# Reading the shares of two experts with two transfers in place of one, in a two-layer decoder kernel

## The chip, the cores and the metric

The kernel runs on one core of a Trainium2 chip. The metric is device time in microseconds (us) of one execution; less is better. The core's engines are TensorE (PE; PEld is its weight load), VectorE (DVE), ScalarE (ACT), GpSimd (POOL) and SyncE (SP), each with an instruction stream of its own, and 16 DMA engines that move data between HBM and SBUF.

## The reference

A decoder of two layers over 32 sequences of 128 tokens with 128 channels. Each layer adds an attention, a cross attention and a feed-forward block to x. All but the last block are as usual and the change leaves them alone. The last one is a mixture of 64 experts of width 64, of which each token uses 6, and a shared expert of width 128:

```python
def _moe_forward(hidden_states, gate_w, gate_bias, eg_w, eu_w, ed_w, sg_w, su_w, sd_w):
    x = hidden_states.reshape(-1, H)
    shared = silu(x @ sg_w.T) * (x @ su_w.T) @ sd_w.T
    scores = sigmoid(x @ gate_w.T) + gate_bias
    ...                       # the best 4 of 8 groups of experts, then the best 6 experts
    topk_w = topk_w / (topk_w.sum(axis=-1, keepdims=True) + 1e-08)
    comb = zeros((T, E)).at[arange(T)[:, None], topk_i].add(topk_w)
    h = silu(einsum('th,eih->eti', x, eg_w)) * einsum('th,eih->eti', x, eu_w)
    routed = einsum('eti,ehi,te->th', h, ed_w, comb)
    return (shared + routed).reshape(B, S, H)
```

The row comb[:, e], one number for each token, is called the shares of expert e below.

## The kernel before, in words

The 4096 tokens are eight groups of 512. For groups 0 and 7 all 64 experts are computed for all tokens ("dense"), and for groups 1 to 6 only the chosen ones ("sparse").

*Dense units.* A unit k takes two experts for one group: units 0 to 31 are group 0, units 40 to 71 group 7. Units 32 to 39 between them are the shared expert of the eight groups. In a dense unit PE multiplies the tokens with the gate and up weights of two experts, 2 x 64 hidden rows on 128 partitions and 512 tokens in the free dimension (`unit_in`, lines 2072 and 2073); ACT takes the silu (line 2275); DVE makes the product (`unit_product`, line 2532), and then multiplies the 128 x 512 tile by the shares, line 2539. In units 0 to 7 POOL does this multiply instead, line 2699. PE then multiplies with the down weights (`unit_out`, line 2095). The order on each engine is written out by hand. On PE it is `unit_in(k + 1)`, routing work, `unit_out(k - 1)`; the hidden tile m.h and the banks have two buffers, so the product of unit k waits for `unit_out(k - 2)`. On DVE it is product, multiply by the shares, then routing work (first group) or a "combine" at the units that `combine_step` lists (last group).

*The shares.* For the multiply, partition i of the tile needs the shares of expert 2p in rows 0 to 63 and of expert 2p + 1 in rows 64 to 127. The shares are turned on PE, copied by ACT and saved to a tensor in HBM, `share_rows` (2 groups, 64 experts, 512 tokens; `save_shares`, line 2739). SP then reads them back for each unit (`load_shares`, line 2749): the two rows of an expert pair, each repeated over 64 partitions, into one of four slots. The slots are memory of other tiles, so in the profile the same transfer goes by the names xr, xf and sgs_a. The read of unit k is issued once the multiply of unit k - 4 is done (`wait_shared`), and the multiply waits for the read (`wait_shares_in`, line 1989), through one semaphore for each slot.

*Sparse rounds.* Between unit 39 and unit 41 lie 34 rounds, in two chunks of 17. POOL scatters the tokens of groups 1 to 6 into lists by expert in HBM (`slots_in`, line 2706, 144 writes of 128 rows); SP loads tiles of 1024 rows from there (line 2758, tile xr), PE transposes them (line 2110) and runs them through the experts (lines 2124, 2131, 2142), and SP stores the results (line 2765). POOL gathers them back for each block of 128 tokens, six reads a block (line 2718), and DVE adds the six with their weights (`combine`, line 2523). Gathers of a chunk start when all of its results are stored, and have four buffers.

*SP's queue* is in program order: the 32 reads of the first group; the loads and stores of the rounds, with the reads of units 40 to 43 issued in round 5; then the reads of units 44 to 71 with the stores of finished groups between them.

Of the kernel before, what the change touches and what calls it, by code (L numbers as in the profile page):

```python
# [40 lines left out]
def wait(engine, semaphore, value):  # L41

    if isinstance(semaphore, Count):
        semaphore, value = semaphore.semaphore, value + semaphore.before
    if not isinstance(value, int) or value > 0:
        engine.wait_ge(semaphore, value)
# [1815 lines left out]
F = 64  # L1862
# [33 lines left out]
SHARE_SLOTS = 4  # L1896
# [7 lines left out]
def dense_before(k):  # L1904

    return min(k, SHARED_FROM) + max(0, k - LAST_FROM)


def place_of(k):

    return (DENSE[0], k) if k < SHARED_FROM else (DENSE[1], k - LAST_FROM)


def added_before(k):

    return (k >= SHARED_FROM) + min(max(0, k - SHARED_FROM), G) + (k >= UNITS)
# [5 lines left out]
def combine_step(n):  # L1922

    if n < GB * 3:
        return LAST_FROM + n - ROUND_COMBINES
    return min(LAST_FROM + 7 + 13 * (n - GB * 3) // 5, UNITS + 1)
# [7 lines left out]
def shares_of(m, k):  # L1934

    return m.share_slots[k >= LAST_FROM][dense_before(k) % SHARE_SLOTS]
# [7 lines left out]
class ExpertSemaphores:  # L1944
# [44 lines left out]
    def wait_shares_in(self, engine, k):  # L1989

        d = dense_before(k)
        wait(engine, self.shares_in[d % SHARE_SLOTS], 16 * (d // SHARE_SLOTS) + 16)

    def wait_shared(self, engine, k):

# [738 lines left out]
def moe_sync(sp, m, s, cross, out, x_view):  # L2734

    def save_shares(g):
        n = DENSE.index(g)
        wait(sp, s.shares_s, n + 1)
        sp.dma_start(m.share_rows[n], m.turned_shares[n]).then_inc(s.shares_out.semaphore, 16)

    def load_shares(k):
        g, p = place_of(k)
        n = DENSE.index(g)
        if p == 0:
            wait(sp, s.shares_out, 16 * n + 16)
        if p >= SHARE_SLOTS:
            s.wait_shared(sp, k - SHARE_SLOTS)
        rows = m.share_rows[n, 2 * p:2 * p + 2, :].unsqueeze(1).broadcast_to([2, F, 512])
        sp.dma_start(shares_of(m, k), rows).then_inc(s.shares_in[dense_before(k) % SHARE_SLOTS].semaphore, 16)

    def load(n):
        chunk, r = ROUNDS[n]
        if r == 0:
            groups = SPANS[chunk][1] - SPANS[chunk][0]
            sp.wait_ge(s.sent[chunk], 16 * GB * EK * groups)
        wait(sp, s.tiles_t, 2 * (n - XBUFS) + 2)
        rows = m.slots_in[chunk][SLOT_ROWS * r:SLOT_ROWS * r + SLOT_ROWS, :]
        sp.dma_start(m.xr[:, n % XBUFS, :, :], rows.rearrange("(p j) c -> p j c", j=TILES)).then_inc(s.tile_in[n % XBUFS], 16)

    def store(n):  # L2760
        chunk, r = ROUNDS[n]
        sp.wait_ge(s.low_tiles, n + 1)
        sp.wait_ge(s.high_tiles, n + 1)
        rows = m.slots_out[chunk][SLOT_ROWS * r:SLOT_ROWS * r + SLOT_ROWS, :]
        sp.dma_start(rows.rearrange("(p j) c -> p j c", j=TILES), m.yr[:, n % YBUFS, :, :]).then_inc(s.tile_out[n % YBUFS], 16)

    def store_result(first, count):
        sp.dma_start(out[first:first + count].rearrange("b t c -> t b c"), x_view[:, first:first + count, :])\
            .then_inc(m.s.stored, 16)

    def store_sparse(first, count):
        sp.wait_ge(s.combined, EK * (first + count - SPARSE[0]))
        store_result(first, count)

    save_shares(DENSE[0])
    wait(sp, cross.scores_t, NC * B)
    for k in range(SHARED_FROM):
        load_shares(k)
    s.wait_shared(sp, SHARED_FROM - 1)
    for chunk in range(len(SPANS)):  # L2780
        load(FIRST_OF[chunk])
        load(FIRST_OF[chunk] + 1)
        for n in range(FIRST_OF[chunk], LAST_OF[chunk] + 1):
            if n + 2 <= LAST_OF[chunk]:
                load(n + 2)
            if n > FIRST_OF[chunk]:
                store(n - 1)
            if n == SHARES_ROUND + 1:
                save_shares(DENSE[1])
            if n == SHARES_ROUND + 3:  # L2790
                sp.wait_ge(s.unit_out, BEFORE_ROUNDS)
                for k in range(LAST_FROM, LAST_FROM + SHARE_SLOTS):
                    load_shares(k)
        store(LAST_OF[chunk])
    sp.wait_ge(s.unit_added, added_before(LAST_FROM))
    store_result(GB * DENSE[0], GB)
    last = GB * SORTED[-1]
    left = list(SORTED[:-1])
    for k in range(LAST_FROM + SHARE_SLOTS, UNITS):
        load_shares(k)  # L2800
        if left and combine_step(GB * (left[0] - SORTED[0]) + GB - 1) + 5 <= k:
            store_sparse(GB * left.pop(0), GB)
    for g in left:
        store_sparse(GB * g, GB)
    store_sparse(last, 2)
    sp.wait_ge(s.unit_added, added_before(UNITS))
    store_result(GB * DENSE[1], GB)
    store_sparse(last + 2, 1)
    store_sparse(last + 3, 1)
# [806 lines left out]
```

## Time and profile before

| | us |
|---|---|
| median of the runs shown (2083.74, 2084.35, 2088.32) | 2084.35 |
| the profiled execution, whole | 2093.11 |
| its span, first to last instruction | 2089.9 |
| PE busy in the span | 1805.3 |
| DVE busy | 1351.9 |
| ACT busy | 1191.9 |
| POOL busy | 860.4 |

All times of rows are microseconds from the start of that span, unless marked ns. Busy time is a sum over stages with different limits: a stage is read from the waits that end last in it. The mixture of experts takes about the last 590 us.

### The profile page before, as it was taken

To read this page: it belongs to the slowest core of one execution; us is meant where nothing else is said; L and a number is where in the kernel's file an instruction comes from. 1 tells how busy PE (TensorE), PEld (TensorE's weight loads), DVE (VectorE), ACT (ScalarE), POOL (GpSimd) and SP (SyncE) were. 2 spreads that over 40 slices of the span, in tenths; PEclk is the share of its full clock that TensorE was granted. 3 is DMA by queue.
4 is the path that set the end of the run, shared out by engine and by line. 5 is a ranking of instruction groups with operands and counts; after the bars stand their busy time and mean duration, and the time that the engine had idled before them with its cause. 6 is when DMAs were issued, how large, how long until landed. Compare 5 with 4: busy or idle time off the path is not lost.

```text
span 2089.9 us, 46444 instructions
## 1 busy us (share of the span) xinstructions
PE 1805.3 (86%) x15804; PEld 1437.4 (69%) x15865; DVE 1351.9 (65%) x3935; ACT 1191.9 (57%) x2841; POOL 860.4 (41%) x1132
## 2 busy tenths in 40 slices
PE   6999999999999999985089999999976795899665
PEld 4877778888888888852077878777634375897332
DVE  4668667777666666658977787767764663465334
ACT  4676567777767767757746767777522133564110
POOL 3555544344444444300026555221057274176541
PEclk7999999999999999997599999999799897999887
DMA  6533570000000000000033444565022144575221
GB/s 180 167 112 112 183 262 2 2 2 2 2 2 2 2 2 2 2 1 1 0 104 100 128 113 127 161 185 157 24 75 95 69 147 162 194 241 191 83 79 62
DMA packets 144383, 184.60 MB, mean 88 GB/s; under 512 B 16972, under 2 KB 112396, under 8 KB 144012
## 3 DMA queue, kind: packets, MB, share of 16 engines
q1 hardware_dynamic: 128780, 157.97, 24.5%
q0 software_dynamic: 9216, 18.89, 3.0%
q10 hardware_dynamic: 6160, 4.78, 0.7%
q8 instruction: 134, 2.20, 0.5%
q14 instruction: 93, 0.76, 0.1%
HBM read 98.84 MB, written 83.00 MB: 87 GB/s over the span
## 4 chain that ended last, share of the span: by engine, by line
PE 63%; DMA 18%; DVE 7%; ACT 4%; SPq 4%; issue 3%; POOL 1%; ACTq 0%; DVEq 0%; POOLq 0%
DMA xr<-share_rows 8%; PE score_banks L285 6%; PE bank L1000 6%; DMA xf<-share_rows 6%; PE bank L1016 6%; PE score_banks L989 5%; PE bank L941 5%; PE bank L942 4%; PE bank L943 4%; PE bank L296 4%; PE score_banks L267 4%; PE score_banks L2124 2%; DMA xr<-slots_in 1%; PE bank L305 1%; PE score_banks L2142 1%
## 5 line engine op out<-in xcount | busy, mean ns | idle before, releaser
L1439 POOL TENSOR_TENSOR pw<-ew,rw 128x410 f32<-128x410 f32 x256 | 223.0, 871 | 369.6 <-DVE rw L1289 368.8
L465 ACT ACTIVATE pt<-score_banks 128x512 f32<-128x512 f32 (+1 forms) x384 | 230.0, 600 | 116.4 <-PE score_banks L285 115.7
L1153 ACT ACTIVATE ew<-score_banks,nmax 128x205 f32<-128x205 f32 x512 | 217.7, 435 | 103.2 <-DVE nmax L1282 102.0
L579 DVE TENSOR_REDUCE nmx<-score_banks 128x4 fp32r<-128x512 f32 (+1 forms) x288 | 171.6, 596 | 123.4 <-PE score_banks L267 120.4
L285 PE MATMUL score_banks<-q_pack,k_diag 128*128 128x128 f32 (+1 forms) x1536 | 240.6, 281 | 0.3
L731 POOL TENSOR_SCALAR_AFFINE_SELECT pt<-pt 128x512 f32<-128x512 f32 x256 | 165.2, 646 | 164.4 <-ACT pt L465 164.4
L285 PEld LDWEIGHTS score_banks<-q_pack,k_diag 128*128 128x128 f32 (+1 forms) x1536 | 192.2, 183 | 47.0 <-issue 37.6
L2718 POOL DMA_INDIRECT yk<-slots_out,idx x144 | 137.7, 956 | 162.7 <-DMA slots_out<-yr 60.2
L267 PE MATMUL score_banks<-k_diag,q_pack 96*128 96x512 f32 (+1 forms) x384 | 190.4, 498 | 2.8 <-DMA k_diag<-k_rows 1.5
L1162 ACT COPY pwt<-bank 128x512 f32<-128x512 f32 x256 | 150.3, 587 | 47.6 <-PE bank L1000 47.6
L2706 POOL DMA_INDIRECT slots_in<-xh,idx x144 | 141.6, 983 | 76.1 <-issue 43.4
L1000 PE MATMUL bank<-ident,pw 128*128 128x128 f32 (+1 forms) x1024 | 160.0, 279 | 8.6 <-ACT pwt L1162 4.1
L1000 PEld LDWEIGHTS bank<-ident,pw 128*128 128x128 f32 (+1 forms) x1024 | 114.8, 145 | 59.3 <-issue 48.4
L296 PE MATMUL bank<-pt,vx 128*32 128x128 f32 (+1 forms) x3072 | 148.0, 286 | 4.7 <-ACT pt L465 2.4
L2095 PEld LDWEIGHTS score_banks<-experts,h 64*128 64x128 f32 x512 | 74.1, 220 | 107.3 <-DVE h L2539 86.3
L2095 PE MATMUL score_banks<-experts,h 64*128 64x128 f32 x512 | 87.9, 321 | 60.1 <-DVE h L2539 57.0
L1282 DVE TENSOR_REDUCE nmax<-score_banks 128x2 f32<-128x410 f32 x256 | 135.8, 572 | 0.0
L1016 PE MATMUL bank<-pwt,vs 128*64 128x128 f32 (+1 forms) x2048 | 128.3, 277 | 0.0
L1016 PEld LDWEIGHTS bank<-pwt,vs 128*64 128x64 f32 (+1 forms) x2048 | 113.6, 137 | 10.6 <-issue 10.6
L575 DVE CUSTOM_DVE_ANT_0 masked<-score_banks,causal 128x128 bf16<-128x128 f32 x384 | 87.9, 287 | 42.1 <-PE score_banks L267 42.0
L296 PEld LDWEIGHTS bank<-pt,vx 128*32 128x32 f32 (+1 forms) x3072 | 91.7, 111 | 26.0 <-issue 13.6
L989 PE MATMUL score_banks<-ks,qs 64*128 64x205 f32 x1024 | 106.9, 346 | 1.2 <-ACT ew L1153 1.2
(449 smaller groups left out, 4610.9 us busy)
## 6 DMA issues: line engine op xcount, KB each, us to landing
slots_in<-zero SPq DMA_DIRECT2D x2, 8704.0 KB, 41.3
xr<-slots_in SPq DMA_DIRECT2D x34, 512.0 KB
slots_out<-yr SPq DMA_DIRECT2D x34, 512.0 KB, 3.1
q_rows<-q_hi SPq DMA_DIRECT2D x96, 128.0 KB, 2.9
q_pack<-q_rows SPq DMA_DIRECT2D x32, 384.0 KB
xr<-share_rows SPq DMA_DIRECT2D x32, 256.0 KB
experts<-in_experts SPq DMA_DIRECT2D x25, 320.0 KB, 3.9
q_rows<-q_lo SPq DMA_DIRECT2D x48, 128.0 KB, 3.1
```

Of the source, the lines that this page charges most:

```text
L267: nc.tensor.matmul(bank.rearrange("p (h k) -> p h k", h=HC), a.queries(b, c)[0:DATA], a.keys_of_heads(b, c)[0:DATA], start=not mask_first, ...
L285: last = nc.tensor.matmul(bank[0:a.keys, 128 * h:128 * h + 128], a.keys_of_head(b, c, h), a.queries(b, c), start=True, stop=True)
L296: last = nc.tensor.matmul(m.mixed[ROWS * h:ROWS * h + ROWS, 128 * c:128 * c + 128], m.vx[0:a.keys, u % 2, HC * c + h, :], m.pt[0:a.keys, c ...
L465: nc.scalar.activation(m.pt[0:a.keys, c, :, :].rearrange("p h t -> p (h t)"), m.flip[c % 2][0:a.keys, :], ACT.Exp).then_inc(s.exped.semaph ...
L579: nc.vector.tensor_reduce(m.nmx[:, b % 2, :, 0, c], m.score[c % 2][:, 0:HC * a.columns].rearrange("p (h k) -> p h k", h=HC)[:, :, 0:a.keys ...
L731: nc.gpsimd.affine_select(probs, probs, [[0, HC], [1, T]], ALU.is_ge, 0.0, base=0, channel_multiplier=-1)\
L989: last = nc.tensor.matmul(score_bank(m, n, h), m.qs[rows, n // 2, n % 2, :], m.ks[rows, n // 2, n % 2, 0:KW], start=True, stop=True)
L1000: last = nc.tensor.transpose(m.turned[0:rows, at:at + 128], m.pw[:, n, h, 128 * part:128 * part + rows], m.ident[:])
L1016: last = nc.tensor.matmul(m.mix[XD * h:XD * h + XD, at:at + 128], m.vs[0:rows, half, k, part, head:head + XD], m.pwt[0:rows, n, probs:prob ...
L1153: last = nc.scalar.activation(m.ew[:, n % 2, h, :], score_bank(m, n, h), ACT.Exp, bias=m.nmax[:, n // 2, 2 * (n % 2) + h:2 * (n % 2) + h + 1],
L1439: nc.gpsimd.tensor_tensor(m.pw[:, n, :, :], m.ew[:, n % 2, :, :], m.rw[:, n % 2, :].unsqueeze(2).broadcast_to([128, 2, KW]), ALU.mult)\
L2095: last = nc.tensor.matmul(out, m.h[rows, k % 2, 128 * q:128 * q + 128], m.down[rows, :, F * e:F * e + F], start=p == 0 and q == 0, stop=p ...
```

## The change

`load_shares` issues two transfers for a unit, each of one row of `share_rows` repeated over 64 partitions, into the lower and the upper half of the slot, in place of one transfer whose source has the two rows outermost and the repetition inside. Each of the two adds 16 to the slot's semaphore, so `wait_shares_in` waits for 32 a use in place of 16. Order, slots and data stay as they were.

```diff
     def wait_shares_in(self, engine, k):
 
         d = dense_before(k)
-        wait(engine, self.shares_in[d % SHARE_SLOTS], 16 * (d // SHARE_SLOTS) + 16)
+        wait(engine, self.shares_in[d % SHARE_SLOTS], 32 * (d // SHARE_SLOTS) + 32)
...
         if p >= SHARE_SLOTS:
             s.wait_shared(sp, k - SHARE_SLOTS)
-        rows = m.share_rows[n, 2 * p:2 * p + 2, :].unsqueeze(1).broadcast_to([2, F, 512])
-        sp.dma_start(shares_of(m, k), rows).then_inc(s.shares_in[dense_before(k) % SHARE_SLOTS].semaphore, 16)
+        for half in range(2):
+            row = m.share_rows[n, 2 * p + half:2 * p + half + 1, :].broadcast_to([F, 512])
+            sp.dma_start(shares_of(m, k)[F * half:F * half + F], row)\
+                .then_inc(s.shares_in[dense_before(k) % SHARE_SLOTS].semaphore, 16)
```

## Rows read from the trace of the kernel before

**Rows 1.** The page, part 4: shares of the chain that ended last, by line.
```profile
DMA xr<-share_rows 8%; PE score_banks L285 6%; PE bank L1000 6%; DMA xf<-share_rows 6%; PE bank L1016 6%; PE score_banks L989 5%; PE bank L941 5%; PE bank L942 4%; PE bank L943 4%; PE bank L296 4%; PE score_banks L267 4%; PE score_banks L21
```
**Rows 2.** The chain in order of time: start, length, what, pieces.
```profile
1527.82 124.06 DMA xr<-share_rows x7
...
1978.76 55.38 DMA xf<-share_rows x3
```
**Rows 3.** Waits of DVE, 1501.3 to 1676.8: total, times, longest.
```profile
DVE h L2539 <- DMA xr<-share_rows: 60.9, 21, 5.9
```
**Rows 4.** Waits of DVE, 1911 to 2080.
```profile
DVE h L2539 <- DMA xf<-share_rows: 71.5, 20, 5.0
DVE h L2539 <- DMA sgs_a<-share_rows: 25.0, 7, 5.7
```
**Rows 5.** Tile share_rows: issues on SP's queue, ns min/median/max, first and last.
```profile
L2749 SPq DMA_DIRECT2D xr<-share_rows x32: 527/5166/7765, 1492.7 to 1653.6; - x32
```
**Rows 6.** Windows: length, busy of PE, PEld, DVE, ACT, POOL, clock, DMA share, GB/s.
```profile
1500.00:1520.00 20.00, 16.43 (x123) 9.77 (x119) 17.70 (x59) 8.45 (x18) 5.09 (x4) 1.00 0.13 51
```
**Rows 7.** Tile bases (one row repeated over 128 partitions, 64 KB): landing.
```profile
DMA to landing us min/median/max: 2.7/2.7/3.6
```
**Rows 8.** Tile w3o (64 KB, not repeated): landing.
```profile
DMA to landing us min/median/max: 2.2/2.2/2.2
```
**Rows 9.** Timeline of SP: start, length of the issue.
```profile
244.60 0.43 SPq L3353 DMA_DIRECT2D bases<-in_L_xattn_bproj  x1
```
**Rows 10.** Timeline of PE: first matmuls of two consecutive dense units.
```profile
1925.45 1.12 PE L2072 MATMUL score_banks<-xf,experts 128*128 128x512 f32 x2
...
1928.46 1.12 PE L2072 MATMUL bank<-xf,experts 128*128 128x512 f32 x2
```
**Rows 11.** Waits of DVE, 1567.9 to 1650.7.
```profile
DVE h L2539 <- DMA xr<-share_rows: 43.9, 14, 3.9
```
**Rows 12.** Window 1567.9:1650.7, lines 2029, 2035, 2048, 2050, 2052, in this order.
```profile
sum 82.80, PE 1.20 PEld 1.00; mean PE 1.20 PEld 1.00
sum 82.80, PE 2.20 PEld 2.45; mean PE 2.20 PEld 2.45
sum 82.80, PE 0.95 PEld 0.83; mean PE 0.95 PEld 0.83
sum 82.80, PE 1.01 PEld 0.81; mean PE 1.01 PEld 0.81
sum 82.80, PE 0.68 PEld 0.48; mean PE 0.68 PEld 0.48
```
**Rows 13.** The same window, all instructions.
```profile
1567.90:1650.70 82.80, 55.26 (x332) 31.30 (x328) 37.90 (x121) 15.18 (x26) 48.04 (x50) 0.87 0.24 86
```
**Rows 14.** Timeline of POOL: the last scatter of chunk 0.
```profile
1629.91 0.96 POOL L2706 DMA_INDIRECT slots_in<-xh,idx  x1 [0.30 <-issue]
```
**Rows 15.** Timeline of PE: the first tile of the rounds is turned.
```profile
1695.82 1.07 PE L2110 MATMUL bank<-ident,xr 128*128 128x128 f32 x8
```
**Rows 16.** Timeline of SP: around the reads ahead for the last group.
```profile
1730.39 1.67 SPq L2749 DMA_DIRECT2D xf<-share_rows  x2
...
1742.20 5.79 SPq L2758 DMA_DIRECT2D xr<-slots_in  x1
```
**Rows 17.** Timeline of PE: its wait in the rounds, idle time before in brackets.
```profile
1759.40 1.97 PE L2110 MATMUL bank<-ident,xr 128*128 128x128 f32 x8 [23.13 <-DMA xr<-slots_in]
```
**Rows 18.** Timeline of DVE: product of unit 45; multiply of unit 71; last combines.
```profile
1925.67 0.69 DVE L2532 TENSOR_TENSOR h<-bank,xr 128x512 f32<-128x512 f32 x1 [1.23 <-PE bank L2095]
...
2078.80 0.69 DVE L2539 TENSOR_TENSOR h<-h,xf 128x512 f32<-128x512 f32 x1 [2.37 <-DMA xf<-share_rows]
...
2083.18 4.67 DVE L2523 SCALAR_TENSOR_TENSOR x<-yk,wk,x 128x128 f32<-128x128 f32 x12
```
**Rows 19.** Timeline of POOL: the second chunk's gathers, first and thirtieth.
```profile
1916.94 0.94 POOL L2718 DMA_INDIRECT yk<-slots_out,idx  x1 [8.21 <-issue]
...
1953.45 0.95 POOL L2718 DMA_INDIRECT yk<-slots_out,idx  x1 [0.30 <-issue]
```

## Prediction

> **What bounds the kernel now.** I read the page first: 18% of the chain that ended last is DMA, and its largest single line is the read of share_rows into the slots, listed once as xr (8%) and once as xf (6%); these are the same transfers into reused memory [rows 1]. Then the chain in order of time: it runs through these reads almost without a break in two stretches, one of the first dense group (units 0 to 31, about 1501 to 1675 us) and one of the last (units 40 to 71, 1911 to 2079 us), while 124 us pass in seven pieces in the one and 55 us in three pieces in the other [rows 2]. Then the waits of DVE, which multiplies each hidden tile by its shares on line 2539: it stood 60.9 us before 21 of 24 multiplies in the first stretch [rows 3] and 71.5 + 25.0 = 96.5 us before 27 of 32 in the second [rows 4]. So the reads, not an engine, pace both stretches.
>
> Why a read is so slow: on SP's queue each holds the queue for 5.17 us in the median [rows 5]. Early in the first stretch, with hardly any other transfer about, the 16 DMA engines are busy for a share of 0.13 and move 51 GB/s [rows 6]. 0.13 x 16 is two engines, 51 / 2.08 = 24.5 GB/s each, and 256 KB at 51 GB/s is 5.1 us: the read runs on two engines. Its source has two rows outermost, and each engine seems to take one. The Trainium skill (DMA: Bandwidth & Descriptors, "Why a DMA increments its semaphore by 16 and not by 1") says the number of engines is the largest up to 16 that divides the outermost size of both sides, so a leading two gives two; the trace agrees with its share of 0.13.
>
> **The change part by part.** It removes 64 transfers of 256 KB and adds 128 of 128 KB; no arithmetic moves. The wait targets double with the increments and cost nothing.
>
> *Transfer.* A half now has one row repeated 64 times, and 64 is outermost on both sides. The nearest rows are the bias loads: one row repeated over 128 partitions, 64 KB, landing 2.7 us after issue [rows 7]; a plain 64 KB load of the same batch lands in 2.2 us [rows 8]. On one engine 64 KB alone would be 2.7 us of transfer, so a repeated row is spread over several. Bounds for the pair: 256 KB / (16 x 24.5) = 0.7 us on all sixteen, 5.1 us if it stayed on two. I take sixteen, the bias load being nearest; anything from four engines (2.6 us) serves the sum below.
>
> *Issue.* SP issues twice a unit. A repeated-row load costs 0.43 us of SP [rows 9], so about 0.9 us in place of 5.17. Queued behind it on SP are the next units' reads, the round tiles and the result stores; all gain. The read of unit k is let go by the multiply of k - 4, four units (12 us) ahead, so 0.9 + 2.7 us is covered; without that cover it would cost some 3.6 us a unit.
>
> *What is late next, dense unit.* Once the data is there, PE: between 1925 and 1931 us it runs unhindered, and its first matmul of consecutive units starts at 1925.45 and 1928.46 [rows 10]. 3.01 us is a unit's floor at the full grant (2.4 GHz). The combines of DVE (2.3 us, in 10 of the units after 45) fit in: a unit with one costs DVE 0.7 + 0.7 + 2.3 = 3.7 us, one without 1.4, two units with one are never adjacent, and 5.1 is less than 6.0.
>
> *First stretch.* DVE also does routing here. From 1567.9 to 1650.7 us, 14 units, it waits 43.9 us for reads [rows 11]; 82.8 - 43.9 = 38.9 us would be left. PE needs 14 x 3.01 = 42.1 plus its routing, 1.20 + 2.20 + 0.95 + 1.01 + 0.68 = 6.0 [rows 12], so 48. Outside it DVE is the longer one and its waits simply go. The saving is 60.9 - (48.1 - 38.9) = 51.7; I take 50, as PE waits for DVE's routing at three places. If PE were granted only the 0.87 that it had there [rows 13], a unit would be 3.46 us and the saving 45; the bounds are 43 and 57.
> Behind it stands POOL's scatter, which the rounds need. Its first 72 writes end at 1629.91 + 1 [rows 14]; it starts on an index that DVE makes in unit 7, so it moves by 2 us at most. With 3.4 us to land and some 6 for the tile read it is done by 1640, and PE first wants a tile at 1695.82 [rows 15], less 50: 1646. Hidden by some 6 us; were the dense part faster still, this would be the bound.
>
> *Rounds.* After round 4 SP issues four reads of the last group's shares ahead. They hold SP from 1730.39 to 1742.20 [rows 16], the round tile issued behind them has to pass them on their two engines, and PE stands for 23.1 us [rows 17]. After: eight issues, 3.5 us, and 1 MB over sixteen engines, 2.7 us. A tile is normally issued some 6 us before PE wants it, so 4 us of the stall should stay: 19 saved (13 to 23).
>
> *Second stretch.* Up to unit 45 (product at 1925.67) nothing changes. Then 26 x 3.01 = 78.3 us to the product of unit 71, 2003.9, and its multiply at 2004.7 in place of 2078.80 [rows 18]: 74 saved. Behind it POOL's gathers of the second chunk: 30 issues from 1916.94 to 1953.45 are 1.26 us each [rows 19]; twelve blocks of six end at 2007.6. Landing about 2.5 (estimated from the 2.2 to 2.7 of two loads [rows 7, 8]), the last combine, half of 4.67 [rows 18], and 2 us of storing give 2014.5, against 2089.9: 75 saved. So the two meet at the same place, and more than 76 isn't to be had. At a grant of 0.87, 62.
>
> **Sum.** 50 + 19 + 74 = 143 us (120 to 156). The profiled execution took 2093.1 us, 3.2 around a span of 2089.9; it becomes 1950 with a span of 1947. The median of the runs shown is 8.8 lower, 2084.35, so I predict **1941 us** (1928 to 1964 by the bounds).
>
> **Rivals.**
> *Slower: the single source row is the limit.* At present two engines each read a row of their own. If the pace comes from the row in memory (2 KB per 84 ns, that is 24.5 GB/s) and not from the engine, each half takes 128 KB / 24.5 = 5.2 us, the two one after the other, 10.4 a unit; it decides from 2.6 us a half on. 52 paced units cost 5.2 us more, and the prefetch in the rounds 20: 2084 + 290 = about 2375. One engine per half would give the same. Against it: 64 KB of one row would then take 2.7 us to move besides the latency, and it landed in 2.7 altogether [rows 7, 8]. But those rows are 512 B. Chance 0.05.
> *No change: the halves run one behind the other at the same total rate.* The pair stays at 5.1 us, plus 0.4 us of issue partly hidden: 2080 to 2095. For it: both go to one queue. Against it: 14 of 16 engines idle [rows 6]. Chance 0.04. The Trainium skill (DMA: Bandwidth & Descriptors, "Rules for kernel authors") advises against splitting a transfer into two partition halves, since both use the same engines and serialize; by that rule this rival holds. The share of 0.13 says the premise, that one transfer already fills all engines, isn't met here.
> *Faster by less.* Issues of such halves cost 2 us each in place of 0.43, so a unit takes 4 us: 26 us less in the second stretch, 14 less in the first: 1981 (1965 to 2050). For it: nothing shows this form on SP. Against it: 0.43 us [rows 9]. Chance 0.09.
>
> **How the numbers follow.** Forecast 0.82, the three rivals 0.05, 0.04 and 0.09. A measurement of this kernel can tell some 0.2%, 4 us, from no change. Faster 0.91 (0.82 + 0.09), within 0.2% 0.03, slower 0.06 (0.05 and 0.01 of the no-change case). The range takes the bounds of the sum and the near end of the third rival: 1924 to 1976.
>
> **What would show it.** Right: the waits of line 2539 for share_rows go from 157 us to under 15; SP's reads take about 0.4 us each, 128 of them; PE's first matmuls of dense units are 3.0 us apart; the stall of 23.1 us before the tile of round 7 or 8 shrinks to about 4; at the end the last unit and POOL's last gather finish together, and DVE's last wait may be on POOL's data. Wrong: the same waits on share_rows at 5 or 10 us a unit (first two rivals), reads of 2 us on SP's queue (third), PE waiting for slots_in at the start of the rounds (the scatter wasn't hidden), or a granted clock under 0.9 in the dense stretches, which makes the saving smaller by some 18 us.

## The result, and the profile after

| | before | after |
|---|---|---|
| median of four runs each, us | 2084.05 (2081.57 to 2088.32) | 1941.47 (1936.4 to 1948.36) |
| the profiled execution, us | 2093.11 | 1936.4 |
| its span, us | 2089.9 | 1933.8 |

The ratio of the two kernels is 0.9316 (0.9281 to 0.9351): 6.8% faster, 142.6 us between the medians, where 143 us and 1941 us were forecast.

Where the time went can be cut out of the two traces at the same four events: DVE's first product of units 0, 32 and 40, and the end of the span. First the timeline of DVE in the kernel before, products of units 0, 32 and 40 (columns: start, length, engine, line, operation, out<-in):

```profile
1501.31 0.69 DVE L2532 TENSOR_TENSOR h<-score_banks,xt 128x512 f32<-128x512 f32 x1 [0.81 <-ACT xt L2275]
...
1676.77 0.62 DVE L2532 TENSOR_TENSOR h<-score_banks,xt 128x512 f32<-128x512 f32 x1
...
1911.06 0.68 DVE L2532 TENSOR_TENSOR h<-score_banks,xr 128x512 f32<-128x512 f32 x1
```

The same timeline of the kernel after, with the multiply of unit 71 and the last combines behind the three products:

```profile
1496.17 0.69 DVE L2532 TENSOR_TENSOR h<-score_banks,xt 128x512 f32<-128x512 f32 x1 [0.81 <-ACT xt L2275]
...
1616.54 0.62 DVE L2532 TENSOR_TENSOR h<-score_banks,xt 128x512 f32<-128x512 f32 x1
...
1829.71 0.68 DVE L2532 TENSOR_TENSOR h<-score_banks,xr 128x512 f32<-128x512 f32 x1
...
1923.70 0.69 DVE L2539 TENSOR_TENSOR h<-h,xf 128x512 f32<-128x512 f32 x1
...
1927.15 4.67 DVE L2523 SCALAR_TENSOR_TENSOR x<-yk,wk,x 128x128 f32<-128x128 f32 x12
```

The multiply of unit 71 starts 94.0 us after the product of unit 40, where it took 167.7 [rows 18]. The differences give the stretches, and "unit 32 to 40" holds the rounds:

| stretch, us | before | after | saved | forecast |
|---|---|---|---|---|
| ahead of unit 0 | 1501.3 | 1496.2 | 5.1 | 0 |
| unit 0 to 32 | 175.5 | 120.4 | 55.1 | 50 |
| unit 32 to 40 | 234.3 | 213.2 | 21.1 | 19 |
| unit 40 to the end | 178.8 | 104.1 | 74.8 | 74 |

Ahead of unit 0 the change alters only the issue of the first reads of shares, for which nothing waits there, so the first row is put down to something else (more on it at the end).

Now the views in which the reads stood before. The chain that ended last, shares by engine and by line: DMA was 18% there and is 2%, and share_rows, which led it with 8% and 6% [rows 1], is gone from the list.

```profile
PE 76%; DVE 11%; ACT 4%; issue 4%; DMA 2%; SPq 2%; POOL 1%; ACTq 0%; DVEq 0%; POOLq 0%
PE score_banks L285 7%; PE bank L1000 7%; PE bank L1016 6%; PE score_banks L989 5%; PE bank L941 5%; PE bank L942 4%; PE bank L943 4%; PE bank L296 4%; PE score_banks L267 4%; PE score_banks L2124 3%; PE score_banks L2095 3%; PE bank L305 2
```

The tile share_rows, SP's issues in ns (shortest/median/longest), first and last: 128 of them at 597 ns in the median, where there were 64, the 32 of the first group at 5.17 us [rows 5].

```profile
L2750 SPq DMA_DIRECT2D xr<-share_rows x64: 444/597/1120, 1487.6 to 1596.7; - x64
L2750 SPq DMA_DIRECT2D xf<-share_rows x48: 444/597/922, 1668.1 to 1912.3; - x48
L2750 SPq DMA_DIRECT2D sgs_a<-share_rows x16: 444/597/603, 1670.8 to 1909.8; - x16
```

The waits of DVE (total, times, longest), first in the 14 units of 1549.5 to 1594.8, then in 1750 to 1934. No line of share_rows is left in either, nor does any engine wait for that tile elsewhere in the trace. Line 2532 now waits for the down product of PE, the engine that became the bound. These answer to [rows 3, 4, 11].

```profile
DVE h L2532 <- PE bank L2095: 4.9, 6, 1.2
...
DVE h L2532 <- PE bank L2095: 21.8, 17, 1.9
```

The windows say the same (columns as in [rows 6]): three quarters of a microsecond in which one unit's read runs alone (first line), the four reads ahead in the rounds (second), the 14 units (third, to be held against [rows 13]), and the last dense group (fourth). In the first line the DMA engines are busy for 0.74 of 16, so at least 11.8 of them have work, where two had [rows 6]. The 0.84 of the second line is not of the reads alone, as a store of 512 KB, issued at 1667.67, moves there too. In the third PE is busy for 45.30 of 45.30 us at a grant of 1.00.

```profile
1507.00:1507.75 0.75, 0.00 (x0) 0.00 (x0) 0.72 (x3) 0.14 (x1) 0.00 (x0) 1.00 0.74 243
1668.00:1672.00 4.00, 4.00 (x38) 4.00 (x38) 2.11 (x5) 2.68 (x5) 2.98 (x4) 1.00 0.84 276
1549.50:1594.80 45.30, 45.30 (x332) 27.11 (x332) 38.58 (x121) 14.74 (x25) 34.94 (x35) 1.00 0.43 138
1830.00:1925.00 95.00, 93.35 (x630) 51.51 (x631) 69.20 (x142) 18.51 (x31) 70.09 (x72) 1.00 0.54 150
```

And in the chain in order of time, the first matmuls of units that stand on it one after the other near the end are 3.01 us apart, as in [rows 10]:

```profile
1910.26 1.06 PE score_banks L2072 x2
...
1913.26 1.05 PE bank L2072 x2
...
1916.27 1.05 PE score_banks L2072 x2
```

In the rounds, the timeline of SP's queue of the kernel after: the eight issues of the reads ahead take 5.3 us in all, where the four took about 11.8, and the round tile behind them is issued at once, in 0.58 us in place of 5.79 [rows 16].

```profile
1668.09 2.63 SPq L2750 DMA_DIRECT2D xf<-share_rows  x4
1670.77 1.24 SPq L2750 DMA_DIRECT2D sgs_a<-share_rows  x2
1672.05 1.25 SPq L2750 DMA_DIRECT2D xf<-share_rows  x2
1673.35 0.58 SPq L2760 DMA_DIRECT2D xr<-slots_in  x1
```

PE's timeline there: it stands 5.38 us for that tile in place of 23.13 [rows 17]. The second row is the start of the second chunk, where the kernel before stood 6.11 us.

```profile
1679.35 1.97 PE L2110 MATMUL bank<-ident,xr 128*128 128x128 f32 x8 [5.38 <-DMA xr<-slots_in]
...
1737.43 1.97 PE L2110 MATMUL bank<-ident,xr 128*128 128x128 f32 x8 [5.82 <-DMA xr<-slots_in]
```

### The profile page after: what moved, and what is told of

Same layout as the page of the kernel before. It is cut to its first block, busy times and chain, and to the rows that moved or that the text cites. A ratio compares the mean times of both kernels' runs of the same rounds, so it can differ in the third digit from the quotient of the medians.

```text
span 1933.8 us, 46508 instructions
## 1 busy us (share of the span) xinstructions
PE 1755.8 (91%) x15804; PEld 1409.7 (73%) x15865; DVE 1354.6 (70%) x3935; ACT 1190.1 (62%) x2841; POOL 863.1 (45%) x1132
## 4 chain that ended last, share of the span: by engine, by line
PE 76%; DVE 11%; ACT 4%; issue 4%; DMA 2%; SPq 2%; POOL 1%; ACTq 0%; DVEq 0%; POOLq 0%
PE score_banks L285 7%; PE bank L1000 7%; PE bank L1016 6%; PE score_banks L989 5%; PE bank L941 5%; PE bank L942 4%; PE bank L943 4%; PE bank L296 4%; PE score_banks L267 4%; PE score_banks L2124 3%; PE score_banks L2095 3%; PE bank L305 2%; PE score_banks L2142 1%; PE score_banks L1816 1%; PE bank L2142 1%
## 5 line engine op out<-in xcount | busy, mean ns | idle before, releaser
L1153 ACT ACTIVATION_READ_ACCUMULATOR ew<-score_banks,nmax 128x1 f32 x512 | 104.6, 204 | 0.0
L458 ACT CAST q_pack<-bank 32x512 fp32r<-32x512 f32 x96 | 55.4, 577 | 71.3 <-PE bank L274 71.2
```

The lines of the kernel that those rows point to most:

```text
L1153: last = nc.scalar.activation(m.ew[:, n % 2, h, :], score_bank(m, n, h), ACT.Exp, bias=m.nmax[:, n // 2, 2 * (n % 2) + h:2 * (n % 2) + h + 1],
```

## The experiments

The theory at this point: a read is slow because its source has two rows outermost and so runs on two DMA engines, and anything that spreads it takes the whole gain, up to PE. Its rival: two transfers overlap where one does not, so the number of transfers is what counts. The first three kernels set the two against each other. The kernel before, measured beside the first four, took 2091.18 us.

**Two transfers, but each still with two rows outermost.**

```diff
-            row = m.share_rows[n, 2 * p + half:2 * p + half + 1, :].broadcast_to([F, 512])
+            row = m.share_rows[n, 2 * p:2 * p + 2, :].unsqueeze(1).broadcast_to([2, F // 2, 512])
```

> Two transfers of 64 partitions for each unit as in the change, but each again with two source rows outermost, each repeated 32 times; the shares are therefore those of both experts in each half, not of one each. Bytes and number of transfers are those of the change. Theory (what counts is how many DMA engines a transfer runs on, and two rows outermost give two): a half takes 128 KB / 49 GB/s = 2.7 us, a pair 5.3, so units are 5.2 to 5.5 us apart again and the time is that of before, 2080 to 2110 us, with the waits of DVE for share_rows back at 140 to 160 us. Rival (splitting the read, with smaller transfers that can overlap, gives the gain): about 1941 us, like the change.

Measured: 2091.51 us, ratio to the kernel before 1.0001 (0.9978 to 1.0024). The waits of DVE are all back, within 0.3 us of [rows 3, 4]:

```profile
DVE h L2539 <- DMA xf<-share_rows: 71.8, 20, 5.0
...
DVE h L2539 <- DMA xr<-share_rows: 60.8, 21, 5.9
...
DVE h L2539 <- DMA sgs_a<-share_rows: 25.3, 7, 5.9
```

The window at the start of the group has the share and the rate of [rows 6], 0.14 and 51 GB/s:

```profile
1500.00:1520.00 20.00, 17.66 (x115) 10.86 (x114) 17.10 (x58) 7.69 (x17) 5.20 (x4) 0.91 0.14 51
```

Splitting by itself brings nothing: the rival falls.

**One transfer, sixteen rows outermost.** Against the kernel before:

```diff
-        rows = m.share_rows[n, 2 * p:2 * p + 2, :].unsqueeze(1).broadcast_to([2, F, 512])
+        first = min(2 * p, E - 16)
+        rows = m.share_rows[n, first:first + 16, :].unsqueeze(1).broadcast_to([16, 128 // 16, 512])
```

> One transfer for each unit as in the kernel before, but its source is sixteen rows outermost, each repeated 8 times; the shares are therefore those of sixteen experts, 8 partitions each. Theory (engines): all sixteen engines run it, the read is off the path, and with one issue in place of two for each unit the time is that of the change or up to 4 us less, 1934 to 1945 us; the stall of PE before the tile in round 6 of the sparse part shrinks from 5.4 to 2 to 4 us as four issues less hold SP. Rival (the splitting): 2084 us as before.

Measured: 1937.77 us, ratio 0.9259 (0.9222 to 0.9295). The stretch of units 0 to 32 takes 120.37 us, as after the change, and the last 104.13. The rounds take 209.81 us, with a stall of 3.73 us behind the four reads ahead, as expected with four issues fewer. One transfer a unit does as well as two, so it is what stands outermost that counts, not the number of transfers. Nor is it the number of different rows read: a half of the change reads one row, with its 64 copies outermost.

**One transfer, four rows outermost** (the same edit with `E - 4`, `first + 4` and `[4, 128 // 4, 512]`).

> One transfer for each unit, its source four rows outermost, each repeated 32 times; the shares are those of four experts, 32 partitions each. Theory (engines): four engines, 256 KB / 98 GB/s = 2.7 us a unit, which is under the 3.01 us that PE needs, so the dense units stay bound by PE: 1940 to 1965 us, most of the excess over the change being in the sparse rounds, where four reads ahead take 11 us on four engines and hold back the tile. If the wait were proportional to the read's time the saving would be half: about 2010 us.

Measured: 1948.59 us, ratio 0.9314 (0.9282 to 0.9347). While a read runs in the quiet start of the group, the share and the rate are twice those of [rows 6], 0.27 and 100 GB/s, that is 4.3 engines:

```profile
1505.00:1509.00 4.00, 3.75 (x26) 2.28 (x25) 3.82 (x15) 1.80 (x4) 1.51 (x2) 1.00 0.27 100
```

Waits of DVE in the last group, and of PE in the rounds:

```profile
DVE h L2539 <- DMA xf<-share_rows: 4.6, 6, 1.2
DVE h L2539 <- DMA sgs_a<-share_rows: 1.8, 2, 1.2
...
PE bank L2110 <- DMA xr<-slots_in: 18.8, 2, 12.5
```

The waits for the reads fell from 96.5 us to 6.4, and the last stretch is 105.56 us against 104.09 after the change. Half of the 5.17 us of [rows 5] is 2.6, under PE's 3.01 us a unit, so in the dense groups four engines very nearly do. The price is paid in the rounds: 222.34 us against 213.17, with a longest stall of 12.5 us where the reads ahead are queued in front of a tile.

**Eight transfers of 16 partitions**, to price an issue (in place of the loop over the halves; the wait counts 128 a use):

```diff
+        for part in range(8):
+            row = m.share_rows[n, 2 * p + part // 4:2 * p + part // 4 + 1, :].broadcast_to([16, 512])
+            sp.dma_start(shares_of(m, k)[16 * part:16 * part + 16], row)\
```

> The reads of the change cut further: eight transfers of 16 partitions (32 KB) for each unit, all on sixteen engines. The data takes no longer; SP issues eight times a unit. At the 0.60 us that an issue of a half took this is 4.8 us a unit, more than the 3.01 us of PE: units 4.8 us apart, so that the second stretch loses 26 x 1.8 = 47 us and the first about 30, the reads ahead hold SP for 19 us in the rounds (10 us more): 2020 to 2040 us. If issues get cheaper with their size (0.45 us, 3.6 us a unit): 1965 to 1985 us. If the issue doesn't matter: 1941 us.

Measured: 1978.36 us, ratio 0.948 (0.9442 to 0.9518). The tile's issues (ns, shortest/median/longest) and, below, a run of them in SP's timeline in the last group:

```profile
L2750 SPq DMA_DIRECT2D xr<-share_rows x256: 302/420/1835, 1483.0 to 1608.2; - x128
```
```profile
1874.86 10.45 SPq L2750 DMA_DIRECT2D xf<-share_rows  x21
1885.65 3.54 SPq L2750 DMA_DIRECT2D sgs_a<-share_rows  x8
```

An issue of 16 partitions takes 0.42 us in the median, not 0.60, and 0.50 in the run of 21 (10.45 / 21), 0.44 in that of eight. Eight of them, 3.4 to 4.0 us, are more than PE's 3.01, and the units of the last group are 3.83 us apart (3.0 after the change). SP issues with hardly a break, standing 1.0 us in all in that group. Here the issues set the pace; with two a unit, 1.2 us, they don't.

**The two groups apart.** In both kernels a condition on the unit's number chooses between the two halves and the single read of before, and the wait adds up accordingly. The first splits only the first dense group (`k < SHARED_FROM`), the second only the last group's reads after the four ahead (`k >= LAST_FROM + SHARE_SLOTS`).

> The split for units 0 to 31 alone; the reads of the last group are one transfer each as before. Theory (three separate places): the stretch from unit 0 to unit 32 takes 120 us as in the change, the rounds keep their stall of 23 us (234 us from unit 32 to unit 40) and the last stretch its 179 us. If a gain in the first stretch were given back later, the rounds would be longer than 234 us by the scatter's wait.

> The split for units 44 to 71 alone; the reads of the first group and the four read ahead in the rounds are one transfer each as before. Theory (three separate places): 175 us from unit 0 to unit 32, 234 us from there to unit 40 with the stall of 23 us, and 104 us from there to the end; about 75 us less than before in all.

Measured, each in one execution: 2037.95 us and 2019.1 us (the kernel before beside them: 2090.76, the median of eleven, and 2091.56, one execution). The stretches, worked out as above:

| us | unit 0 to 32 | 32 to 40 | 40 to the end |
|---|---|---|---|
| before | 175.5 | 234.3 | 178.8 |
| first group only | 122.3 | 234.0 | 179.0 |
| last group's later reads only | 175.9 | 234.6 | 104.8 |
| the change | 120.4 | 213.2 | 104.1 |

The gains lie apart and add up: 53 us, 74 us, and the rounds keep their 234 us until the four reads ahead are split too. In both kernels PE's longest wait for a round tile stays at that of [rows 17]. Waits of PE with the first group split:

```profile
PE bank L2117 <- DMA xr<-slots_in: 30.7, 5, 22.9
```

and with the last group's later reads split:

```profile
PE bank L2117 <- DMA xr<-slots_in: 29.9, 3, 23.3
```

**What binds the last stretch.** By the prediction the last unit and POOL's last gather finish together. If so, a lighter PE changes little there. In this kernel units 45 to 71 leave out the matmul with the up weights.

```diff
-            nc.tensor.matmul(gates, m.gate_up[:, 0, columns], m.xf[g], start=True, stop=True)
-            nc.tensor.matmul(ups, m.gate_up[:, 1, columns], m.xf[g], start=True, stop=True).then_inc(s.unit_in, 1)
+            last = nc.tensor.matmul(gates, m.gate_up[:, 0, columns], m.xf[g], start=True, stop=True)
+            if k < 45:
+                last = nc.tensor.matmul(ups, m.gate_up[:, 1, columns], m.xf[g], start=True, stop=True)
+            last.then_inc(s.unit_in, 1)
```

> The change, but units 45 to 71 leave out the second matmul of unit_in (the up weights), so that the product there uses what the bank held before. PE's unit falls from 3.01 to about 2.1 us. Theory (POOL's gathers of the second chunk end where PE's units end, so they are the next bound): the last stretch, from the product of unit 40 to the end, falls from 104 us by 1 to 3 us only, to 101 to 103, and DVE waits for the gathers' data before combines. Rival (the gathers have room): it falls to some 85 us, DVE's own work of 1.4 us a unit and 2.3 us a combine being the bound.

Measured: 1940.09 us in one execution; the last stretch takes 104.04 us against 104.09. DVE's waits for gathered rows in it (after the change there were none), POOL's last gather, and DVE's last combines:

```profile
DVE x L2525 <- DMA yk<-slots_out,idx: 14.2, 6, 5.2
```

```profile
1931.47 0.94 POOL L2720 DMA_INDIRECT yk<-slots_out,idx  x1 [0.30 <-issue]
```
```profile
1933.96 2.29 DVE L2525 SCALAR_TENSOR_TENSOR x<-yk,wk,x 128x128 f32<-128x128 f32 x6 [2.92 <-DMA yk<-slots_out,idx]
```

With 27 matmuls fewer on PE the stretch is as long as it was, and DVE's last idle time is put down to the gathered rows. The gathers bind right behind PE. DVE uses the last of them 1.55 us after their last issue ends (1933.96 - 1932.41). The 1 to 3 us that were expected did not come: the second chunk's gathers began 5.60 us after the product of unit 40, where it was 3.56 after the change, and took as long from first to last issue, 91.6 us against 91.2. Why they began later is open; the 2.0 us hide what little a lighter PE would have brought.

**A better version?** The stall left in the rounds lies behind eight issues in one batch, and with the same bytes in four issues it was 3.73 us in place of 5.38. The first of three kernels measured together is the change again; the second spreads the reads ahead over four rounds; the third does that too and stores each row of shares eight times, so that one transfer can read 16 rows outermost (second diff).

```diff
-                for k in range(LAST_FROM, LAST_FROM + SHARE_SLOTS):
-                    load_shares(k)
+            if SHARES_ROUND + 3 <= n < SHARES_ROUND + 3 + SHARE_SLOTS:
+                load_shares(LAST_FROM + n - SHARES_ROUND - 3)
```
```diff
+        sp.dma_start(m.share_rows[n], m.turned_shares[n].unsqueeze(1).broadcast_to([E, 8, 512])).then_inc(s.shares_out.semaphore, 16)
...
+        rows = m.share_rows[n, 2 * p:2 * p + 2].rearrange("e r t -> (e r) t").unsqueeze(1).broadcast_to([16, 8, 512])
```

> The changed kernel itself, as the measure for the next two on the same chip: 0.93 of the time of before, with the stretches as in its first profile: product of unit 0 to that of unit 32 120 us, on to unit 40 213 us, on to the end 104 us. If the stall of 5.8 us at the fourth tile of the rounds belongs to the change it is there again; if it was chance it is gone.

> The change, with the reads of units 40 to 43 issued one in each of rounds 5 to 8 and not all four in round 5. Theory (the stall of 5.4 us at the tile after these reads comes from eight issues of 0.6 us on SP's queue in a row): one read a round costs 1.2 us, less than the slack of a tile, so that stall goes and the stretch from unit 32 to unit 40 shrinks by 5 us: 0.9975 of the change. Rival (the stall is the DMA engines' load there, not SP's queue): the stall is spread but stays, no difference.

> As the run before, but share_rows holds each row eight times (the save writes 1 MB and not 128 KB), and a unit's read is one transfer of sixteen source rows outermost, each repeated 8 times. One issue of 0.51 us a unit in place of two of 0.60. Dense units are bound by PE, so they gain nothing; the save in round 3 may hold back a tile by 2 to 3 us. Expected: within 4 us of the run before, either way.

| | us | ratio to before | unit 32 to 40 |
|---|---|---|---|
| the change again | 1939.68 | 0.9277 (0.9239 to 0.9314) | 216.4 |
| reads ahead spread | 1940.18 | 0.9276 (0.9238 to 0.9314) | 208.0 |
| the same, rows stored eight times | 1948.7 | 0.9318 (0.9284 to 0.9351) | 214.5 |

PE's wait after the reads ahead, in its timeline, first the change again:

```profile
1679.96 1.97 PE L2110 MATMUL bank<-ident,xr 128*128 128x128 f32 x8 [5.72 <-DMA xr<-slots_in]
```

then the spread version:

```profile
1686.77 1.10 PE L2110 MATMUL bank<-ident,xr 128*128 128x128 f32 x8 [1.21 <-DMA xr<-slots_in]
...
1697.47 1.09 PE L2110 MATMUL bank<-ident,xr 128*128 128x128 f32 x8 [0.70 <-DMA xr<-slots_in]
```

Spreading shortens that stall from 5.72 us to two of 1.21 and 0.70. Over the rounds PE stands 8.5 us for tiles in place of 12.2, and it is busy for 192.95 us in place of 197.82, for the same matmuls: after the long stall it worked at a granted clock of 0.50, the lower of its two levels (1.2 GHz), and after the short one at 1.00. The windows of PE right behind the two stalls, first the change again, then the spread version (columns as in [rows 6]):

```profile
1679.96:1684.00 4.04, 4.04 (x19) 4.04 (x20) 0.00 (x0) 1.49 (x3) 2.90 (x4) 0.50 0.50 197
```
```profile
1687.00:1691.00 4.00, 4.00 (x38) 4.00 (x37) 1.27 (x3) 2.50 (x5) 3.08 (x4) 1.00 0.82 285
```

So the rounds are 8.4 us shorter in the profile, where 5 were expected, but the two times can't be told apart. The interval of each ratio is some 8 us either way, ahead of unit 0 alone the two profiled executions differ by 12.0 us the other way (1506.8 against 1494.7), and the rounds of the change itself differ by 3.3 us between its two profiles (213.2 and 216.4). The third kernel is no faster, its interval overlapping the first's. Its rounds have a stall of 3.68 us that lies ahead of its first spread read (issued at 1685.99) and behind its larger store of shares (issued at 1669.40); the expected cost of that store was 2 to 3 us.

```profile
1680.34 1.97 PE L2110 MATMUL bank<-ident,xr 128*128 128x128 f32 x8 [3.68 <-DMA xr<-slots_in]
```

That accounts for part of its 6.4 us in the rounds; the rest is not worked out. No version was found that beats the change.

## Why the prediction came out as it did

**The cause** held. The reads paced both dense stretches because each ran on two engines. With two rows outermost in both halves the gain is gone (1.0001), with four the waits are nearly gone, with sixteen the gain is whole (0.9259). The share of the 16 DMA engines while a read runs is 0.13 to 0.14 with two rows outermost, 0.27 with four and 0.74 with sixty-four. The Trainium skill (DMA: Bandwidth & Descriptors, "Why a DMA increments its semaphore by 16 and not by 1") makes the number of engines the largest up to 16 that divides the outermost size on both sides. The first two shares agree with its two and four engines; the third fits its sixteen but, at 11.8 engines in a window that short, doesn't measure them. What the change alters, besides splitting, is the outermost size, from 2 to 64. The Trainium skill (DMA: Bandwidth & Descriptors, "Rules for kernel authors") advises against two partition halves, since both run on all sixteen engines and serialize; here the one transfer ran on two. The 1.0001 of the first experiment and the 0.9259 of a single transfer agree with it that splitting gains nothing of itself.

**First stretch: mis-sized.** The step "PE needs 14 x 3.01 = 42.1 plus its routing, 6.0, so 48" gave 50 us saved; 55.1 were saved. The 14 units took 45.2 us by the products of units 13 and 27. PE was busy all of it, so the bound was the right one, and too long by 2.9 us. The routing's rows were read at a grant of 0.87; at 1.00 the same five lines are 1.20 + 2.00 + 0.73 + 0.79 + 0.56 = 5.28 us, and in PE's timeline, where rows overlap, they stretch a unit by less than their length: a unit with eight of the gate's matmuls, 1.00 us by their row, took 3.84 us, 0.83 over the floor (PE's timeline after, below). Another 1.7 us is the reserve I took off "as PE waits for DVE's routing at three places", which PE's busy time shows it did not need. The fear that the grant stays at 0.87 also fell: PE, kept busy, was granted 1.00 in this window.

```profile
1553.88 1.12 PE L2072 MATMUL score_banks<-xf,experts 128*128 128x512 f32 x2
...
1555.70 1.00 PE L2035 MATMUL bank<-gate_w,xf 128*128 128x64 f32 x8
...
1557.72 1.13 PE L2072 MATMUL bank<-xf,experts 128*128 128x512 f32 x2
```

**The scatter** stayed hidden, as forecast. Of the kernel after, the waits of SP's queue, and below them those of PE in 1620 to 1915:

```profile
SPq L2757 <- DMA slots_in<-xh,idx: 30.3, 1, 30.3
```
```profile
PE bank L2110 <- DMA xr<-slots_in: 11.2, 2, 5.8
```

SP stands 30.3 us for the scatter, with nothing urgent behind it; PE's two waits for tiles are the 5.38 and 5.82 us shown further up, so at the first tile of the rounds it had none. But the room was less than the 6 us forecast: SP's wait ended at 1627.65, and PE turned the first tile at 1634.85, 7.2 us later, of which the forecast itself gave some 6 to the tile's read. That leaves about 1 us (an estimate), so the scatter stands close behind PE in the first stretch.

**Issue: mis-sized, harmless in the dense units.** 0.43 us was taken from a load of one row over 128 partitions [rows 9]; a half takes 0.60. Two are 1.2 us of a unit's 3.01. In the rounds it shows: the eight issues took 5.3 us where 3.5 were forecast, and the stall behind them is 5.4 us where 4 was. The rival that needed 2 us an issue fell, though its mechanism is real: with eight issues a unit it sets the pace.

**Rounds**: 21.1 us for 19, within its 13 to 23, but not by the stall alone. The stall gave back 23.13 - 5.38 = 17.75; the rest is PE's busy time over the rounds, 198.95 us before and 195.48 after for the same work, at a mean grant of 0.92 and 0.97, a term that the sum did not have. In the second profile of the change the rounds took 216.4 us, 17.9 saved.

**Last stretch**: 74.8 us for 74, 104.1 us long for 103.4. PE's 3.01 us a unit and the gathers' end meet, and taking work off PE showed the second (104.04).

**The rivals.** A single source row as the limit would have paced a unit at 10.4 us; they are 3.0 apart. Halves one behind the other at the old rate is what the first experiment's kernel shows, and the change doesn't. The slow issue is dealt with above.

**The sum came closer than its terms.** The three stretches saved 151.0 us in the profiles, against 143. The profiled execution of before (2093.11) lay above its median and that of after (1936.4) was the shortest of its four, so the medians differ by 142.6 only. In the later comparison the same two kernels stood at 2090.76 and 1939.68, 151.1 apart. So the forecast of the saving was some 8 us low, mostly in the first stretch, and that the median fell on 1941 owes something to a median of before that was 7 us lower here than there.

## What to carry to other kernels

Where a read paces a stage, multiply the DMA share of a quiet window by 16: if only two or four engines have work, look at which size stands outermost on source and target, and put a multiple of sixteen there (sixteen and sixty-four served here), in one transfer or several. How many transfers it takes is secondary, as long as their issues on the queue (0.4 to 0.6 us each here) add up to less than the next bound of a unit. Look also at what is queued behind a batch of reads ahead: here some 20 us of the gain lay there, and came only when that batch was split too. A stall of PE of 5.7 us cost more than its length, as PE came back from it at a granted clock of 0.50.

## What was not expected of the hardware

An issue on SP's queue has no one price: 0.42 us for one row over 16 partitions, 0.60 for one row over 64, and 0.515 for sixteen rows, each repeated eight times, over 128, as for four rows repeated 32 times (medians of the tile share_rows in four kernels; the line of the sixteen rows is below). What sets it is not settled.

```profile
L2750 SPq DMA_DIRECT2D xr<-share_rows x32: 514/515/602, 1496.7 to 1605.3; - x32
```

The start of unit 0, ahead of which these kernels differ only in the first reads of shares and, in one of them, in their store, came between 1491.6 and 1506.8 us. It went with the clock granted in 1070 to 1495 us. The window of the kernel with eight transfers:

```profile
1070.00:1495.00 425.00, 407.01 (x4527) 331.57 (x4527) 312.62 (x1492) 298.60 (x650) 167.44 (x289) 1.00 0.47 134
```

and of the one with spread reads:

```profile
1070.00:1495.00 425.00, 409.75 (x4363) 336.59 (x4395) 300.74 (x1456) 288.65 (x628) 165.45 (x287) 0.94 0.47 131
```

With 1.00 granted unit 0 began at 1491.6, with 0.94 at 1506.8; the kernel after had 0.98 and 1496.2. That is 15 us in code that is the same, as much as the difference between some of these versions, which is why the stretches, repeating within 1 to 3 us in the dense groups, were compared and not totals. What makes the grant differ there is open.
